# Two of an encoder unit's four query-block loads (one of an expert unit's two) issued from GpSimd's queue instead of SyncE's

**Trace summary.** One profiled execution on the slowest core, in us unless ns is written; L12 is line 12 of the kernel. 1 busy time (PEld: TensorE's weight loads), 2 busy tenths in 40 slices (PEclk: granted clock), 3 DMA queues, 4 the chain that ended last, 5 costly groups with the idle time before them and its releaser, 6 DMA issues. The chain is left out here.

```text
span 1758.4 us, 40658 instructions
## 1 busy us (share of the span) xinstructions
PE 1504.9 (86%) x12256; PEld 1119.4 (64%) x12256; DVE 1128.8 (64%) x3106; ACT 1203.7 (68%) x2165; POOL 516.9 (29%) x907
## 2 busy tenths in 40 slices
PE   0777787489999989999999899999998999989995
PEld 0444454267777767677777676767766767767763
DVE  6566775356666656666666566666666666677663
ACT  3233333168888877788888787888886877778874
POOL 4222221113222222222322232222222234344433
PEclk9889999689999999999999999999999999999998
DMA  4333332222222222222222223222222232222220
GB/s 115 95 91 100 98 100 69 73 87 77 74 72 72 72 78 72 89 72 72 75 78 81 60 78 91 82 73 72 76 79 68 72 89 79 78 78 78 78 64 10
DMA packets 109892, 137.21 MB, mean 78 GB/s; under 512 B 14272, under 2 KB 95808, under 8 KB 109824
## 3 DMA queue, kind: packets, MB, share of 16 engines
q1 hardware_dynamic: 102176, 115.81, 23.4%
q0 software_dynamic: 7680, 20.98, 3.4%
HBM read 70.54 MB, written 65.01 MB: 77 GB/s over the span
## 5 line engine op out<-in xcount | busy, mean ns | idle before, releaser
L764 ACT ACTIVATE probs<-exp_ps 128x512 f32<-128x512 f32 x896 | 525.0, 591 | 415.4 <-PE exp_ps L876 414.7
L628 DVE TENSOR_REDUCE negm<-mxp 128x2 f32<-128x512 f32 (+1 forms) x1152 | 610.8, 568 | 189.0 <-PE mxp L855 148.2
L849 PE MATMUL mxp<-kst_l,qbd_l 127*128 127x256 f32 x2048 | 406.0, 309 | 48.8 <-DMA qbd_l<-split_L 43.6
L849 PEld LDWEIGHTS mxp<-kst_l,qbd_l 127*128 127x128 f32 x2048 | 355.9, 197 | 94.0 <-DMA qbd_l<-split_L 64.9
L876 PE MATMUL exp_ps<-qbd_l,kst_l 128*128 128x512 f32 x768 | 364.9, 489 | 52.7 <-ACT exp_ps L785 48.5
L785 ACT ACTIVATE exp_ps<-masktf 128x512 f32<-128x512 f32 x513 | 308.3, 601 | 16.7 <-DVE rest L696 6.5
L454 POOL TENSOR_SCALAR veps<-mv 128x2 f32<-128x2 f32 x144 | 31.6, 219 | 932.0 <-DVE mv L586 928.8
L855 PE MATMUL mxp<-maskb,identb 128*128 128x256 bf16 x1024 | 294.5, 288 | 0.0
L899 PE MATMUL pvp<-probs,vst_l 128*32 128x256 f32 (+1 forms) x4096 | 219.5, 332 | 0.1
L876 PEld LDWEIGHTS exp_ps<-qbd_l,kst_l 128*128 128x128 f32 x768 | 143.9, 194 | 102.3 <-ACT exp_ps L785 57.7
L674 DVE COPY ost<-pvp 128x512 f32<-128x512 f32 x80 | 55.3, 692 | 207.9 <-PE pvp L899 207.9
(11 more groups left out here) (91 smaller groups left out, 1869.2 us busy)
## 6 DMA issues: line engine op xcount, KB each, us to landing
split_L<-hi SPq DMA_DIRECT2D x256, 128.0 KB, 2.1
kst_l<-split_L SPq DMA_DIRECT2D x64, 384.0 KB
qbd_l<-split_L SPq DMA_DIRECT2D x256, 96.0 KB
split_L<-lo POOLq DMA_DIRECT2D x128, 128.0 KB, 2.1
split_F<-hi SPq DMA_DIRECT2D x64, 128.0 KB, 2.1
kst_f<-split_F SPq DMA_DIRECT2D x16, 384.0 KB, 3.9
qbd_f<-split_F SPq DMA_DIRECT2D x32, 192.0 KB, 4.5
split_F<-lo POOLq DMA_DIRECT2D x32, 128.0 KB, 2.4
```

What stands on the lines that cost most here:

```text
L628: dve.tensor_reduce(negm[:, s, qt, h0:h0 + 2], mxp[:, (plan.max_chunks * g + ch) % 3, :].rearrange("p (h t) -> p h t", h=2)[:, :, 0:keys], ...
L764: act.activation(probs[:, g[0], ch, :], exp_ps[:, (plan.exp_chunks * g[0] + ch) % 2, :], ACT.Exp, scale=plan.scale).then_inc(q.b_exp, 1)
L849: last = pe.matmul(mxp[:, bank, k * T:(k + 1) * T], qbd[plan.name][0:MAX_ROW, s, h, qt * P:(qt + 1) * P], kst[plan.name][0:MAX_ROW, s, g[0 ...
```

**Timings so far.**

| | before |
|---|---|
| time, median of 3 runs | 1759.45 us (1759.01 to 1762.12) |
| profiled execution | 1760.48 us, span 1758.4 us |
| PE busy | 1504.9 us (86%) |
| ACT busy | 1203.7 us (68%) |
| DVE busy | 1128.8 us (64%) |
| POOL (GpSimd) busy | 516.9 us (29%) |
| queue of SyncE and the like, q1 | 115.81 MB, 23.4% of 16 engines' span |
| queue of GpSimd, q0 | 20.98 MB, 3.4% |
| granted TensorE clock, mean | 0.969 |

**Reference program.**

```python
def mha(x, mask, Wi, bi, Wo, bo):                   # encoder: 16 heads of 8
    q, k, v = jnp.split(x @ Wi.T + bi, 3, axis=-1)  # then split into heads
    scores = jnp.einsum('bhqd,bhkd->bhqk', q, k) / math.sqrt(HD) + mask[None]
    attn = jax.nn.softmax(scores, axis=-1)
    return jnp.einsum('bhqk,bhkd->bhqd', attn, v)...  @ Wo.T + bo
for i in range(4):
    x = x + mha(layer_norm(x, ...), mask, ...)      # mask: causal and ALiBi
    h = jax.nn.gelu(layer_norm(x, ...) @ ffn1_w[i].T + ffn1_b[i], approximate=False)
    x = x + (h @ ffn2_w[i].T + ffn2_b[i])
# expert block: 8 heads of 16, not causal; segment e uses the first 128 / 2**e columns
xn = _layernorm(x)
return x + encoder(xn) + expert(xn)
```

**Patch.** In step "stack+" SyncE issues the keys' load and the first half of the query loads; GpSimd issues the other half on a semaphore pair of its own, after the same three waits. PE waits for both semaphores, and whoever overwrites `split` (SyncE's and GpSimd's stores of the parts) waits for both as well.

```diff
-        self.stack_dmas = self.hg + 1
+        self.stack_dmas = self.hg // 2 + 1
+        self.pool_stack_dmas = self.hg // 2
...
+        self.pool_stk = [sem(f"{name}_pool_stk{s}") for s in range(2)]
...
                 wait_past(sp, q.stk[s], 16 * plan.stack_dmas * r)
                 settle(sp, passed_sp)
+                wait_past(sp, q.pool_stk[s], 16 * plan.pool_stack_dmas * r)
+                settle(sp, passed_sp)
                 sp.wait_ge(q.a_hi, u + 1)
...
                 qd = qbd[plan.name][:, s].bitcast(F32).rearrange("p (g i) t -> p g i t", g=GROUPS)
-                for i in range(plan.hg):
+                for i in range(plan.hg // 2):
                     sp.dma_start(qd[i * rows:(i + 1) * rows, :, i, :],
                                  sc[0, i].rearrange("c d (g t) -> (c d) g t", t=T)).then_inc(q.stk[s], 16)
...
                         wait_past(pool, q.stk[s], 16 * plan.stack_dmas * r)
+                        settle(pool, passed_pool)
+                        wait_past(pool, q.pool_stk[s], 16 * plan.pool_stack_dmas * r)
+                        settle(pool, passed_pool)
                         pool.wait_ge(q.a_lo, u + 1)
...
+                    elif step == "stack+":
+                        pool.wait_ge(q.parts[s], 16 * 4 * (r + 1))
+                        settle(pool, passed_pool)
+                        pool.wait_ge(q.lo_parts[s], 16 * 2 * (r + 1))
+                        settle(pool, passed_pool)
+                        wait_past(pool, q.b_s, plan.exp_chunks * GROUPS * (u - 1))
+                        settle(pool, passed_pool)
+                        rows = COPIES * plan.dh
+                        qd = qbd[plan.name][:, s].bitcast(F32).rearrange("p (g i) t -> p g i t", g=GROUPS)
+                        for i in range(plan.hg // 2, plan.hg):
+                            pool.dma_start(qd[i * rows:(i + 1) * rows, :, i, :],
+                                           split[plan.name][s][0, i].rearrange("c d (g t) -> (c d) g t", t=T))\
+                                .then_inc(q.pool_stk[s], 16)
...
                         if g == [0, 0]:
                             pe.wait_ge(q.stk[s], 16 * plan.stack_dmas * (r + 1))
+                            pe.wait_ge(q.pool_stk[s], 16 * plan.pool_stack_dmas * (r + 1))
```

**After the run.** The kernel now needs 1.5% less time.

The changed kernel took 1734.07 us (median of 4, 1730.39 to 1739.33) beside 1760.78 us of the kernel before; the ratio is 0.985, 95% interval 0.9821 to 0.9879. Timed once more in another comparison, it took 1740.28 us (median of 9) beside 1751.60 us: 0.9929, interval 0.9903 to 0.9954. The two intervals don't meet; both say faster, by 27 us in one and by 11 us in the other.

The account below looks back on a forecast made before the run. PE, the fullest engine, working in order, was taken as the bound. Waits of 38.9 us plus about 3 in the fills, 42 less 13 coming back, gave 29 us saved: 1730 us, 8 in 10 between 1714 and 1751.

Parts of the forecast that it names:

- Where PE stood: At the first maximum product, PE waits once a unit for the last query load, issued at 1042.83; PE goes on at 1045.11.
- SyncE's half comes up to 1.6 us earlier: On SyncE's queue, two issues of 0.81 us fewer per encoder unit bring its query loads up to 1.6 us earlier.
- two cases: Landing of SyncE's half: set by issuing, up to 1.6 us earlier; set by the engines' transfer rate, some 0.7 us earlier.
- The smaller figure of the prediction: If transfer rate sets the landing, SyncE's half comes some 0.7 us earlier, estimated from a quarter of the bytes moved ahead.
- the wait therefore goes in every unit: At PE's first maximum product, either earlier landing exceeds the wait, so 38.9 us go outside the fills: encoder 31.3, expert 7.6.
- a third comes back as waits for DVE and ACT: Next in PE's loop, waits for DVE's maxima and ACT's exponentials take back a third of the saving, 13 us of 42.
- The sum: Over the whole kernel, 42 us of waits saved less 13 us that come back gives a gain of 29 us.
- the first term: PE's waits for loads in encoder and expert block: 38.9 us saved, with about 3 us more in the fills, 42 us.
- The strongest way to be slower: GpSimd's scattered loads come late, PE waits 0.5 us more in 80 units: about 1800 us; chance of slower 0.07.

**Why the prediction was right in its time and wrong in two steps.**

Predicted were 1730 us (1714 to 1751) and faster; measured 1734.07 beside 1760.78 us of before, and in a second comparison 1740.28 beside 1751.60. The likeliest time was nearly met. The gain was forecast as 29 us where 27 and 11 us were measured, so that it came out so close in the first comparison is in part luck, as the sum below shows.

**Main cause: the head start, not the second queue.** GpSimd's half of the query loads needs only the last score product, while SyncE first sends the row of maxima and the keys. In a middle unit GpSimd starts at 1041.68 us, SyncE's keys at 1042.90. With that head start taken away in the encoder and both queues kept, the kernel took 1754.30 us beside 1740.28 us of the changed and 1751.60 us of the kernel before: nothing was left of the gain. With it taken away everywhere it took 1748.84 us beside 1753.24 us of before: 4.4 us were left. With the head start given to the last layer as well, where GpSimd had come too late for it, it took 1731.54 us. The packets say the same: in layers 1 to 3 the last one came 5.3 us after the keys' issue before, 5.2 and 5.0 us after it in the two kernels with two queues and no head start, 4.7 and 4.5 us in two traces of the changed kernel (medians of 48 units).

**Where PE stood: right.** The prediction said that PE stands once a unit for the last query load. That wait fell from 43.6 to 27.1 us in the encoder and from 12.5 to 5.3 in the expert block. With half of these loads left out the kernel took 1712.32 us beside 1753.24 of before.

**That SyncE's half comes up to 1.6 us earlier, as its queue is that much shorter: wrong.** The forecast allowed for two cases, that issuing sets the landing or that the transfer rate does; issuing alone does not. From the keys' issue to PE's first maximum product it took 6.02 us before and 5.92 us with two queues and no head start (medians of the units with a wait), though SyncE's last load was issued about 1.6 us sooner; what was saved in issuing came back in landing (2.4 us before, 3.8 us there, from the last issue of SyncE). 768 KB in 6 us are some 130 GB/s, but that is an average with the start and the landing in it: in one unit of each kernel the DMA engines were busy half of this time (0.50 before, 0.49 with two queues and no head start), so what holds the landing back isn't shown. The smaller figure of the prediction, 0.7 us for a quarter of the bytes moved ahead, was the one that held, as the last packet came 0.6 to 0.8 us sooner in the changed kernel; but a quarter of the 5.5 us that it names is 1.4 us, so the figure doesn't follow from its own working. The Trainium skill says on its page DMA: Bandwidth & Descriptors, section Issuing engines are not separate DMA queues, that transfers started by any engine run on the same 16 DMA engines and interleave. The runs fit that: two queues with no head start took 1754.30 us beside 1751.60 with one, and 1748.84 beside 1753.24.

**That the wait therefore goes in every unit: wrong.** It nearly goes where there is a head start: in layers 1 to 3 it fell from 24.3 to 8.1 us, in layer 4 only from 7.0 to 6.6. In the last layer GpSimd does the final norm's operations before its loads and issues them at 1603.29, behind the keys' at 1603.10; the 15 steps took 326.5 us there as before. The prediction took GpSimd's idle time from a unit in the middle of the encoder and applied it to all 64. The order was the reason: with the second step of the final norm behind the loads, and nothing else changed, layer 4 took 319.8 us, and the kernel 8.7 us less.

**That a third comes back as waits for DVE and ACT: the size was fair, the place wrong.** PE's wait for ACT stayed (48.5 and 48.3 us). What grew is its wait for the row of maxima, from 4.2 to 13.9 us in the encoder: in the middle unit that small load is issued 0.15 us behind GpSimd's first, and it lands later than before. Its landings, from 400 to 1380 us (us, min/median/max), in the kernel before:

```profile
DMA to landing us min/median/max: 2.2/2.2/2.5
```

and in the changed kernel:

```profile
DMA to landing us min/median/max: 2.2/2.9/3.4
```

With the head start taken away in the encoder the median was 2.2 us again, and PE's wait for the row 4.2 us.

**The sum: luck in part.** By the rows, the waits for query loads fell by 16.5 + 7.2 = 23.7 us (42 forecast), and those for the row of maxima grew by 9.7 + 3.6 = 13.3 us (13 forecast to come back). That leaves 10.4 us, where 29 were forecast, and close to the 11.5 us by which PE's idle time fell in all. The profiled span fell by 21.2 us: the other 9.7 us are PE's busy time, 1504.9 us before and 1495.2 after, for which the prediction had no term. Of these 4.4 us lie in the expert block, where the granted clock was 0.91 in the trace of before and 0.935 in that of the changed kernel. So the size of the first term was wrong, by the last layer and the units that still wait, and a term that was not in the sum made up for it.

**The strongest way to be slower did not come.** GpSimd's loads were issued in 0.61 us each and landed 2.9 us after their issue in the middle layers.

**What stays open.** Why two comparisons of the same two kernels give 0.985 and 0.9929, with intervals apart, isn't shown. A part is the granted clock: it was 0.9685 on average over the four runs of the changed kernel in the first and 0.9649 over the nine in the second. In twenty runs of the kernel before, the one at the lowest clock (0.963) took 1757.73 us and the one at the highest (0.977) 1745.80 us, by which 0.0036 are about 3 of the 6.2 us (an estimate). The 9 us between the two times of the kernel before are not explained. Nor is it shown why the kernel with no head start anywhere was a little faster than before (0.9976) and the one with none in the encoder a little slower (1.002), though the code of the encoder is the same in both: in one trace of each, layers 1 to 3 took 1023.4 and 1036.5 us, beside 1022.3 and 1023.9 us in the changed kernel. So what two queues are worth without a head start is known only as lying between a loss of 3 us and a gain of 4.

**What to carry to other kernels.**

Before loads are spread over two engines' queues, look whether faster issuing brings the last landing forward: here the loads were all issued 1.6 us sooner and the last packet came 0.1 to 0.3 us sooner. A second queue pays when it can start earlier, because its engine isn't behind another wait; so compare when each engine is free of earlier waits and work in every phase of the kernel, also in the one where it has extra work, and put the loads ahead of that work. And check what small, urgent load the early bytes will run into.

**What the runs showed of the hardware.**

- The stack of one unit, 768 KB as one load of 384 KB in rows of 4 KB and four of 96 KB in rows of 1 KB, took 6.02 us on one queue and 5.92 us on two, from its first issue to PE's start (medians of the units of layers 1 to 3 that PE waited in).
- A load of 16 KB landed 2.2 us after its issue, and 2.9 us after it with 192 KB of GpSimd's issued around it.
- GpSimd issues a query load of 96 KB in 0.61 us, SyncE in 0.76 us in the kernel before and in 0.82 us beside GpSimd's in the changed one.
- GpSimd's first data packet started 1.3 us after its issue in the changed kernel; the first 4 KB packet of SyncE's keys started 1.1 us after theirs (medians of 48 units).
- In twenty runs of the kernel before, the one at a granted clock of 0.963 took 1757.73 us, the one at 0.977 1745.80 us.
- A single profiled execution can mislead about a variant: the one of the kernel without a head start in the encoder took 1745.08 us where the median of twelve was 1754.30 us, and the one with none anywhere showed an encoder as short as the changed kernel's.
